# Matmuls into an unused accumulator bank, placed ahead of TensorE's waits in the first five tiles of the attention chains

## The chip, the cores and the metric

One core of a Trainium2 chip runs the whole program. The metric is the device time of one execution in microseconds (us). Three runs of the kernel before took 662.41, 661.42 and 665.02 us; the median is 662.41 us.

## What is computed

The reference is a decoder of two layers in float32 on 8 sequences (tiles) of 128 tokens with 128 features. Each of the six blocks is added to its own input, after a layer norm:

```
x = x + attn0(norm(x))        # 16 heads of 8, causal softmax, LoRA-merged weights
x = x + xattn0(norm(x), ctx)  # linear attention: features elu+1, running sum over tokens
x = x + ffn0(norm(x))         # 8 experts of 256, the best two of each token
x = x + attn1(norm(x))        # linear attention, 16 heads of 64, gated
x = x + xattn1(norm(x), ctx)  # 16 heads of 8, softmax under an input mask
x = x + ffn1(norm(x))         # 8 experts of 512, the best one of each token
```

The tiles depend on each other only in the expert blocks, where four tiles at a time are sorted by expert.

## The kernel before

A tile's block is a chain of small steps that go from engine to engine, and two chains are interleaved. In the code A1 is attn0, A2 xattn0, G3 and K3 the gate and the experts of ffn0, L4 attn1, A5 xattn1, G6 and K6 ffn1. The upper stream runs A1 on tiles 0 to 7 and then L4; the lower stream runs A2 and G3 on one tile after the other and then A5 and G6; a side stream runs the experts. While A1 works on tile t, A2 works on tile t-1. This work on A1 of tile t and A2 of tile t-1 is called a pair below; the pairs of t = 1, 2, 3, 4 take the time from about 42 to 166 us, and A1 of tile 0 runs alone before them.

Each engine has one order of steps, written out by hand (the strings of ORDER, read by `in_turn` from line 96 on): a digit names the stream whose next step is issued, and a step ends at a `yield`. An engine runs its steps strictly in that order, and a step that waits for a semaphore holds back all that is behind it.

TensorE's steps of A1 on a tile, in `pe_attention`, are: the transpose of the normed tile (line 1016), q and k (1032, 1038), v (1041), the scores for the row maximum in two halves (masks through 1063, scores 1068), the transpose of the negative maximum `nm` (1075, after the wait at 1073), the transposed scores in two halves (masks 1083, scores 1088, after the wait for `qa` at 1078), the weighted sum of v (`weigh`, 1051), the transposes of `yq` (1124, wait at 1122) and of `y` (1128, wait at 1127), and the output projection (1131). A2 has no maximum: it has scores (1105), a row sum (1115), `weigh`, and the same end. TensorE's order within a pair, from the maximum on, is: A1 `nm` transpose; A1 first half of the transposed scores; A2 scores; A1 second half; A2 row sum; A2 `weigh`; A1 `weigh`; A2 `yq` transposes; A1 `yq` transposes; A2 `y` transpose; A2 projection; A1 `y` transpose; A1 projection; then the gate's transpose (1138), and A1's line 1016 of the next tile.

The other engines: VectorE reduces the maxima (540), makes `nm` (544 to 549), `qa` (554), A2's weights (586) and `y` (559, 562, 595), adds the residual (600) and runs the layer norms (497 to 506) with two steps on GpSimd (415, 417); ScalarE takes q and k out of the accumulator (891), the exponentials (898), `yq` (910) and `yT` (913).

The accumulator has eight banks. A1 and L4 use 0 to 2, A2 and A5 use 3 to 5, the experts 6 and 7. Bank 7 also takes one product of the LoRA merge before tile 0. `ident_b` and `causal_b` are bfloat16 constants that lines 1063 use as well.

Of the kernel before, what the change touches and what calls it, by code (L numbers as in the profile page):

```python
# [115 lines left out]
def build(nc, ins, out):  # L116
    ctx = ExitStack()
    with ctx:
        def sb(name, shape, dt=F32):
            return ctx.enter_context(nc.sbuf_tensor(name, shape, dt))  # L120
# [21 lines left out]
        ident_b = sb("ident_b", [128, 128], BF16)  # L142
        ones_b = sb("ones_b", [128, 128], BF16)
        lower_tb = sb("lower_tb", [128, 128], BF16)
        causal_b = sb("causal_b", [T, NG, T], BF16)
# [5 lines left out]
        PS = ctx.enter_context(nc.psum_tensor("PS", [128, 8, 512], F32))  # L151
# [71 lines left out]
        A1 = attention("a1", None, 0, True, "w1", causal_b, causal_tb, False)  # L223
# [790 lines left out]
        def pe_xT(e, s, t):  # L1014
            e.wait_ge(s["xn_ready"], s["first"] + t + 1)
            e.transpose(PS[:, s["bank"], 0:T], s["xn"][:], ident).then_inc(s["xT_out"], 1)  # L1016
            yield

        def pe_attention(e, s, t):
            b0 = s["bank"]  # L1020
            n = s["first"] + t + 1
            yield from pe_xT(e, s, t)
            kvT = s["kvT"][:] if s["kv_ctx"] else s["xT"][:]
            if t == 0:
                e.wait_ge(s["load"], 16)
            if s is A5 and t == 0:
                e.wait_ge(input_masks_ready, 2 * NG)
            e.wait_ge(s["xT_ready"], n)
            if s["kv_ctx"] and t:
                e.wait_ge(F3["logits_ready"], t if s is A2 else B + t)  # L1030
            for g in range(NG):
                last = e.matmul(PS[:, b0 + 1, g * T:(g + 1) * T], s["wqk"][:, g, :], s["xT"][:], start=True, stop=True)  # L1032
            last.then_inc(s["q_out"], 1)
            yield
            if s["kv_ctx"]:
                e.wait_ge(s["kvT_ready"], t + 1)
            for g in range(NG):
                last = e.matmul(PS[:, b0 + 2, g * T:(g + 1) * T], s["wqk"][:, NG + g, :], kvT, start=True, stop=True)  # L1038
            last.then_inc(s["k_out"], 1)
            yield  # L1040
            last = e.matmul(PS[:, b0, 0:D], kvT, s["w"]["wv"], start=True, stop=True)
            if not s["soft"]:
                last = e.matmul(PS[:, b0, D:2 * D], s["xT"][:], s["w"]["wq"], start=True, stop=True)
            last.then_inc(s["v_out"], 1)
            yield


            def weigh(i):
                e.wait_ge(s["p_ready"], NI * (n - 1) + i + 1)
                for g in range(NG):  # L1050
                    last = e.matmul(PS[QUAD * g:QUAD * (g + 1), b0 + 2, i * T:(i + 1) * T], s["v"][:, NG * i + g, :],  # L1051
                                    s["p"][:, i, g, :], start=True, stop=True)
                if i == NI - 1:
                    last.then_inc(s["yq_out"], 1)

            if s["soft"]:
                e.wait_ge(s["split_ready"], 2 * n)
                e.wait_ge(s["v_ready"], n)
                for pair in ((0, 1), (2, 3)):
                    for i in pair:  # L1060
                        if i == 3:
                            e.wait_ge(s["max_ready"], NI * (n - 1) + 1)
                        e.matmul(PS[:, b0 + (1, 2, 0, 1)[i], :], ident_b[:], s["mask"][:].rearrange("p g k -> p (g k)"),
                                 start=True, stop=False, skip_group_check=True)
                    for i in pair:
                        bank, rows = b0 + (1, 2, 0, 1)[i], slice(QUAD * i, QUAD * (i + 1))
                        for g in range(NG):
                            last = e.matmul(PS[:, bank, g * T:(g + 1) * T], s["qks"][rows, g, :], s["qks"][rows, NG + g, :],  # L1068
                                            start=False, stop=True, skip_group_check=True)
                        last.then_inc(s["s_out"], 1)  # L1070
                    yield
                    yield
                e.wait_ge(s["nm_ready"], 2 * n)
                for g in range(NG):
                    last = e.transpose(PS[:, b0 + 2, g * T:(g + 1) * T], s["nm"][:, g].rearrange("p i s -> p (i s)"), ident)
                last.then_inc(s["nmT_out"], 1)
                yield
                e.wait_ge(s["qa_ready"], n)
                for pair in ((0, 1), (2, 3)):
                    for i in pair:  # L1080
                        if i >= 2:
                            e.wait_ge(s["p_ready"], NI * (n - 1) + i - 1)
                        e.matmul(PS[:, b0 + i % 2, :], ident_b[:], s["mask_t"][:].rearrange("p g q -> p (g q)"), start=True,  # L1083
                                 stop=False, skip_group_check=True)
                    for i in pair:
                        bank, rows = b0 + i % 2, slice(QUAD * i, QUAD * (i + 1))
                        for g in range(NG):
                            last = e.matmul(PS[:, bank, g * T:(g + 1) * T], s["qks"][rows, NG + g, :], s["qa"][rows, g, :],  # L1088
                                            start=False, stop=True, skip_group_check=True)
                        last.then_inc(s["st_out"], 1)  # L1090
                    yield
                    yield
                for i in range(NI - 1):
                    yield
            else:
                e.wait_ge(s["split_ready"], 2 * n)
                e.wait_ge(s["v_ready"], n)
                for i in range(NI):
                    bank, rows = b0 + (1, 2, 0, 1)[i], slice(QUAD * i, QUAD * i + SLOT)
                    if i == 2:  # L1100
                        e.wait_ge(s["qlow_ready"], n)
                    if i == 3:
                        e.wait_ge(s["p_ready"], NI * (n - 1) + 1)
                    for g in range(NG):
                        last = e.matmul(PS[:, bank, g * T:(g + 1) * T], s["qks"][rows, NG + g, :], s["qks"][rows, g, :],  # L1105
                                        start=True, stop=True)
                    last.then_inc(s["st_out"], 1)
                    yield
                    if i == 2:
                        yield  # L1110
                yield
                yield
                e.wait_ge(s["qrow_ready"], n)
                e.wait_ge(s["p_ready"], NI * (n - 1) + 3)
                e.matmul(PS[:, b0, 0:D], s["mask_t"], s["qrow"][:], start=True, stop=True).then_inc(s["z_out"], 1)
                yield
            if not s["soft"]:
                e.wait_ge(s["p_ready"], NI * (n - 1) + 2)
            for i in range(NI):
                weigh(i)  # L1120
            yield
            e.wait_ge(s["yq_ready"], n)
            for i in range(NI):
                last = e.transpose(PS[:, b0 + (0 if s["soft"] else 1), i * 128:(i + 1) * 128], s["yq"][:, i, :], ident)  # L1124
            last.then_inc(s["yb_out"], 1)
            yield
            e.wait_ge(s["y_ready"], n)
            e.transpose(PS[:, b0 + (1 if s["soft"] else 0), 0:T], s["y"][:], ident).then_inc(s["yT_out"], 1)
            yield
            e.wait_ge(s["yT_ready"], n)  # L1130
            e.matmul(PS[:, b0 + 2, 0:D], s["yT"][:], s["w"]["wo"], start=True, stop=True).then_inc(s["o_out"], 1)
            yield
# [261 lines left out]
```

## Time and profile before

| | |
|---|---|
| median of three runs | 662.41 us |
| the profiled execution | 661.81 us |
| its span, first to last instruction | 660.0 us |
| mean granted clock of TensorE, share of full speed | 0.826 |
| TensorE matmuls busy | 501.7 us (76%) |
| VectorE busy | 362.5 us (55%) |
| ScalarE busy | 234.9 us (36%) |
| GpSimd busy | 117.3 us (18%) |

The profiled execution is 1.8 us longer than its span, and 0.6 us under the median. Busy shares are means over stages with different limits. A matmul's end in the trace is modelled, and matmuls overlap, so a duration of one matmul is more than its step in a row of them. The granted clock is 1.0 for 2.4 GHz and 0.5 for 1.2 GHz; values between are means over a stretch.

### The profile page before, as it was taken

The page shows a single profiled execution, that of the slowest core. Times are in us where ns is not written, and L with a number is a line of the kernel's source. Part 1 is how long each engine was busy: PE and PEld are TensorE (multiplying, and loading weights), DVE is VectorE, ACT ScalarE, POOL GpSimd, SP SyncE. Part 2 cuts the span into 40 slices and gives each one's busy share as a digit, 9 for nine tenths or more (in the row PEclk, how much of TensorE's full clock was granted, in tenths as well). Part 3 has the DMA queues.
Part 4 walks back from the last instruction along what each step waited for, and adds up shares of the span by engine and source line. Part 5 has one row for each costly group of instructions (what it writes and reads, how often), then busy time and mean ns, then how long its engine had stood idle before and what let it go on. Part 6 is the DMA issues. An engine that isn't in the chain of part 4 may idle for free.

```text
span 660.0 us, 10570 instructions
## 1 busy us (share of the span) xinstructions
PE 501.7 (76%) x3879; PEld 383.7 (58%) x3904; DVE 362.5 (55%) x1057; ACT 234.9 (36%) x662; POOL 117.3 (18%) x226
## 2 busy tenths in 40 slices
PE   4677877868788988586899998787899996641661
PEld 2365656555557776455486777556587875421651
DVE  2327465565857585675768575676567474320111
ACT  1233424242425354332445454243444552120230
POOL 5010202020330010334210000603040203005002
PEclk9656767586768799778999999898899997655996
DMA  9900000000014233101312221100432410005451
GB/s 294 355 3 1 0 1 1 1 1 0 13 38 119 84 113 107 54 20 50 116 57 85 83 90 38 33 1 16 141 91 72 120 38 24 5 4 172 125 165 44
DMA packets 32884, 45.81 MB, mean 69 GB/s; under 512 B 3232, under 2 KB 24352, under 8 KB 32704
## 3 DMA queue, kind: packets, MB, share of 16 engines
q1 hardware_dynamic: 31040, 41.46, 20.1%
q0 software_dynamic: 1792, 3.67, 1.8%
q8 instruction: 31, 0.51, 0.3%
q14 instruction: 21, 0.17, 0.1%
HBM read 36.21 MB, written 8.91 MB: 68 GB/s over the span
## 4 chain that ended last, share of the span: by engine, by line
PE 53%; DVE 21%; DMA 9%; ACT 6%; issue 5%; POOL 4%; SPq 1%; POOLq 0%; DVEq 0%; ACTq 0%
PE PS L1032 5%; PE PS L1051 4%; PE PS L1253 4%; DVE a_mx L540 4%; PE PS L1038 4%; DMA w_ring<-in_w_dram 4%; PE PS L1088 4%; PE PS L1178 3%; PE PS L1083 3%; PE PS L1208 3%; PE PS L1250 3%; PE PS L1124 2%; DVE a_qks L515 2%; ACT a_p L898 2%; PE PS L1286 2%
## 5 line engine op out<-in xcount | busy, mean ns | idle before, releaser
L898 ACT ACTIVATE a_p<-PS 128x512 f32<-128x512 f32 x64 | 35.7, 595 | 97.0 <-PE PS L1088 96.9
L415 POOL TENSOR_TENSOR f_ve<-f_mv,f_eps 128x1 f32<-128x1 f32 x16 | 3.0, 188 | 352.6 <-DVE f_mv L501 352.6
L891 ACT ACTIVATE a_qk<-PS,in_w 128x128 f32<-128x128 f32 x192 | 53.8, 375 | 29.2 <-PE PS L1032 28.0
L1253 PE MATMUL PS<-in_w,a_xT 128*128 128x512 f32 x96 | 49.8, 613 | 4.0 <-DVE l_q L789 3.7
L540 DVE TENSOR_REDUCE a_mx<-PS 128x4 f32<-128x512 f32 x64 | 41.6, 682 | 10.6 <-PE PS L1068 10.1
L1051 PE MATMUL PS<-a_p,a_v 128*32 128x128 f32 x768 | 40.5, 363 | 2.5 <-ACT a_p L898 1.4
L1032 PE MATMUL PS<-a_xT,in_w 128*128 128x128 f32 x192 | 36.4, 350 | 3.5 <-ACT a_xT L879 3.2
L754 DVE TENSOR_SCALAR hidden<-PS,w_ring 128x128 f32<-128x128 f32 x44 | 12.3, 342 | 45.4 <-PE PS L1208 45.2
L462 POOL DMA_INDIRECT y_in<-f_ys,f_slot x24 | 23.8, 991 | 75.1 <-DMA f_ys<-y_out_sb 69.4
L1032 PEld LDWEIGHTS PS<-a_xT,in_w 128*128 128x128 f32 x192 | 32.1, 252 | 7.4 <-ACT a_xT L879 5.2
L1178 PE MATMUL PS<-xbT,w_ring 128*128 128x128 f32 x240 | 33.5, 283 | 3.0 <-DMA w_ring<-in_w_dram 1.5
L1051 PEld LDWEIGHTS PS<-a_p,a_v 128*32 128x32 f32 x768 | 26.9, 144 | 12.4 <-ACT a_p L898 8.2
L1166 PE MATMUL PS<-in_consts,xb_in 128*128 128x128 f32 x52 | 16.5, 317 | 23.0 <-DMA xb_in<-f_xs 17.3
L1178 PEld LDWEIGHTS PS<-xbT,w_ring 128*128 128x128 f32 x240 | 29.3, 191 | 7.1 <-issue 3.8
L1088 PEld LDWEIGHTS PS<-a_qa,a_qks 32*128 32x128 f32 x256 | 23.1, 247 | 17.0 <-issue 17.0
L1208 PE MATMUL PS<-xbT,w_ring 128*128 128x128 f32 x176 | 26.0, 293 | 8.8 <-DMA w_ring<-in_w_dram 5.5
L440 POOL DMA_INDIRECT f_xs<-xn_all,f_slot x24 | 24.8, 1035 | 34.3 <-DVE f_slot L663 18.4
L1208 PEld LDWEIGHTS PS<-xbT,w_ring 128*128 128x128 f32 x176 | 22.9, 202 | 13.2 <-DMA w_ring<-in_w_dram 9.0
L974 ACT ACTIVATE work<-work 128x512 f32<-128x512 f32 x32 | 20.3, 633 | 25.0 <-DVE work L782 24.9
L586 DVE TENSOR_TENSOR a_p<-PS,in_consts 128x512 f32<-128x512 f32 x32 | 20.7, 684 | 14.1 <-PE PS L1105 14.1
L1016 PE MATMUL PS<-in_consts,a_xn 128*128 128x128 f32 x32 | 11.8, 370 | 21.7 <-DVE a_xn L506 21.7
L924 ACT ACTIVATE xbT<-PS 128x128 f32<-128x128 f32 x52 | 14.5, 278 | 38.9 <-PE PS L1166 38.8
(180 smaller groups left out, 1143.6 us busy)
## 6 DMA issues: line engine op xcount, KB each, us to landing
w_ring<-in_w_dram SPq DMA_DIRECT2D x30, 384.0 KB, 3.0
w_ring<-in_w_dram SPq DMA_DIRECT2D x22, 514.0 KB, 3.6
f_ys<-y_out_sb SPq DMA_DIRECT2D x52, 64.0 KB, 1.5
xb_in<-f_xs SPq DMA_DIRECT2D x10, 320.0 KB, 5.3
in_w<-in_w_dram SPq DMA_DIRECT2D x1, 3072.0 KB, 13.2
f_xs<-xb_in SPq DMA_DIRECT2D x2, 960.0 KB, 9.9
in_w<-in_w_dram SPq DMA_DIRECT2D x2, 772.0 KB, 10.0
f_xs<-xb_in SPq DMA_DIRECT2D x2, 704.0 KB, 7.4
```

The lines of the kernel that those rows point to most:

```text
L440: e.indirect_dma_start(g["xs"], bass.IndirectOffsetOnAxis(ap=g["slot"][:, c, j:j + 1], axis=0), xn_all[:, t, :], None).then_inc(f["scatter ...
L462: e.indirect_dma_start(y_in[:, gather % GRING, c, :], None, g["ys"], bass.IndirectOffsetOnAxis(ap=g["slot"][:, c, j:j + 1], axis=0)).then_ ...
L540: e.tensor_reduce(s["mx"][:, i, :], PS[:, b0 + (1, 2, 0, 1)[i], :].rearrange("p (g k) -> p g k", g=NG), AX.X, ALU.max).then_inc(s["max_rea ...
L891: last = e.activation(s["qk"][:, a + g, :], PS[:, b0 + 1 + a // NG, g * T:(g + 1) * T], ACT.Identity, bias=s["w"]["bqk"][:, a + g:a + g + 1])
L898: e.activation(s["p"][:, i].rearrange("p g q -> p (g q)"), PS[:, b0 + i % 2, :], ACT.Exp, scale=float(HD) ** -0.5).then_inc(s["p_ready"], 1)
L1032: last = e.matmul(PS[:, b0 + 1, g * T:(g + 1) * T], s["wqk"][:, g, :], s["xT"][:], start=True, stop=True)
L1038: last = e.matmul(PS[:, b0 + 2, g * T:(g + 1) * T], s["wqk"][:, NG + g, :], kvT, start=True, stop=True)
L1051: last = e.matmul(PS[QUAD * g:QUAD * (g + 1), b0 + 2, i * T:(i + 1) * T], s["v"][:, NG * i + g, :], s["p"][:, i, g, :], start=True, stop=True)
L1088: last = e.matmul(PS[:, bank, g * T:(g + 1) * T], s["qks"][rows, NG + g, :], s["qa"][rows, g, :], start=False, stop=True, skip_group_check ...
L1178: last = e.matmul(PS[:, bank_of(m), at:at + T], w[:, at:at + 128], xbT[:, m % 2, :], start=True, stop=True)
L1208: last = e.matmul(PS[:, bank_of(m), at:at + T], w[:, at:at + 128], xbT[:, m % 2, :], start=True, stop=True)
L1253: last = e.matmul(PS[:, bank, :], s["xT"][:], w[:, u % 2 * HALF4:(u % 2 + 1) * HALF4], start=True, stop=True)
```

## The change

A new helper issues n matmuls of 128x128 by 128x512 in bfloat16 into bank 7. Nothing reads what they write, no semaphore is waited for or raised by them. It stands ahead of four waits: 4 matmuls ahead of the wait for `nm`, 2 ahead of that for `qa` (these two in A1 alone), 2 ahead of `yq` and 2 ahead of `y` (in A1 and A2). It acts in A1 on tiles 0 to 4 and in A2 on tiles 0 to 3: 10 matmuls in each of five tiles and 4 in each of four, 66 in all. A5, whose predecessor is another, is not touched.

```
+        def pe_fill(e, s, t, n):
+            if s["before"] is None and t < 5 or s["before"] is A1 and t < 4:
+                for _ in range(n):
+                    e.matmul(PS[:, 7, :], ident_b[:], causal_b[:].rearrange("p g k -> p (g k)"), start=True, stop=True)
...
+                pe_fill(e, s, t, 4)
                 e.wait_ge(s["nm_ready"], 2 * n)
...
+                pe_fill(e, s, t, 2)
                 e.wait_ge(s["qa_ready"], n)
...
+            pe_fill(e, s, t, 2)
             e.wait_ge(s["yq_ready"], n)
...
+            pe_fill(e, s, t, 2)
             e.wait_ge(s["y_ready"], n)
```

## Rows read from the trace of the kernel before

**Rows 1.** Page, 40 slices of the span: busy tenths, and granted clock in tenths.
```profile
PE   4677877868788988586899998787899996641661
...
PEclk9656767586768799778999999898899997655996
```

**Rows 2.** Page, chain that ended last: shares of the span by engine.
```profile
PE 53%; DVE 21%; DMA 9%; ACT 6%; issue 5%; POOL 4%; SPq 1%; POOLq 0%; DVEq 0%; ACTq 0%
```

**Rows 3.** Busy time in stretches: length, each engine (count), PEclk, DMA share, GB/s.
```profile
79.40:86.00 6.60, 4.72 (x39) 3.60 (x40) 6.47 (x15) 4.49 (x15) 0.00 (x0) 1.00 0.01 2
86.30:99.60 13.30, 11.72 (x109) 8.65 (x110) 7.42 (x16) 3.12 (x6) 0.00 (x0) 0.50 0.00 0
99.90:103.00 3.10, 2.02 (x12) 1.21 (x10) 1.91 (x9) 0.55 (x2) 0.27 (x2) 1.00 0.02 5
103.40:109.80 6.40, 5.28 (x23) 4.89 (x23) 1.71 (x8) 1.77 (x7) 2.66 (x8) 0.50 0.00 0
130.70:137.10 6.40, 3.55 (x22) 2.45 (x21) 3.67 (x18) 1.14 (x5) 2.10 (x7) 1.00 0.00 0
137.40:140.50 3.10, 3.10 (x16) 2.87 (x15) 0.85 (x3) 2.07 (x9) 0.93 (x3) 0.50 0.00 0
```

**Rows 4.** Chain of waits, 82 to 108 us: start, length, what.
```profile
88.29 0.66 DVE a_qa L554
...
88.99 1.04 PE PS L1083 x2
...
95.61 3.57 PE PS L1051 x64
99.18 1.38 PE PS L1124 x8
...
105.70 2.07 PE PS L1032 x8
```

**Rows 5.** Timeline, third A1 tile: start, length, instruction, count [idle before <- releaser].
```profile
87.09 1.12 PE L1075 MATMUL PS<-in_consts,a_nm 128*128 128x128 f32 x4 [2.11 <-DVE a_nm L549]
...
88.99 1.04 PE L1083 MATMUL PS<-causal_tb,ident_b 128*128 128x512 bf16 x2 [0.78 <-DVE a_qa L554]
...
91.11 1.08 ACT L898 ACTIVATE a_p<-PS 128x512 f32<-128x512 f32 x2 [6.98 <-PE PS L1088]
...
91.96 1.89 DVE L586 TENSOR_TENSOR a_p<-PS,in_consts 128x512 f32<-128x512 f32 x3 [1.71 <-PE PS L1105]
...
94.92 0.69 DVE L586 TENSOR_TENSOR a_p<-PS,in_consts 128x512 f32<-128x512 f32 x1 [1.07 <-PE PS L1105]
...
101.20 0.49 PE L1131 MATMUL PS<-in_w,a_yT 128*128 128x128 f32 x2 [0.37 <-ACT a_yT L913]
...
102.17 0.49 PE L1131 MATMUL PS<-in_w,a_yT 128*128 128x128 f32 x2 [0.37 <-ACT a_yT L913]
...
102.90 0.28 DVE L497 BATCH_NORM_STATS2 a_stat<-in_x 128x6 f32<-128x128 f32 x1
```

**Rows 6.** Timeline, later stretches whose granted clock is 1.0, TensorE.
```profile
357.24 0.59 PE L1063 MATMUL PS<-mask_b,ident_b 128*128 128x512 bf16 x2
...
363.79 0.38 PE L1083 MATMUL PS<-mask_tb,ident_b 128*128 128x512 bf16 x1
...
397.46 0.67 PE L1088 MATMUL PS<-a_qa,a_qks 32*128 32x128 f32 x8
```

**Rows 7.** Chain of waits, 250 to 255 us, granted clock 1.0.
```profile
252.03 1.01 PE PS L1051 x32
...
254.13 0.44 PE PS L1124 x4
```

**Rows 8.** Timeline, first A1 tile, TensorE: idle ahead of three of the places.
```profile
29.58 0.63 PE L1083 MATMUL PS<-causal_tb,ident_b 128*128 128x512 bf16 x1 [1.18 <-DVE a_qa L554]
...
36.68 1.12 PE L1124 MATMUL PS<-in_consts,a_yq 128*128 128x128 f32 x4 [0.72 <-ACT a_yq L910]
38.47 0.48 PE L1128 MATMUL PS<-in_consts,a_y 128*128 128x128 f32 x1 [0.68 <-DVE a_y L562]
```

## The prediction

> **What bounds the kernel now.** I read the page's slices first: TensorE is busy in most of them, and its granted clock is 0.5 to 0.8 in those up to about 200 us and near 1.0 in most from 215 to 560 us [rows 1]. The chain that ended last goes through TensorE for 53% of the span and through VectorE for 21% [rows 2]. Time is to be won where TensorE works at half clock and others wait for it. The table by stretches says where that is [rows 3]: in the pair of A1's third tile the clock is 1.0 from 79.4 to 86.0 us, 0.5 from 86.3 to 99.6, 1.0 from 99.9 to 103.0 and 0.5 from 103.4 to 109.8. The four pairs repeat this pattern. The low stretch of 13.3 us holds 11.72 us of TensorE work. The chain of waits says what that work costs: up to 88.95 us VectorE carries it, and from 88.99 to 100.86 us it is TensorE alone, ten pieces, of which the first and the two longest are shown [rows 4]. The timeline gives the waits: 2.11 us ahead of the `nm` transposes and 0.78 us ahead of the transposed scores [rows 5]. The `yq` transposes follow `weigh` with none (95.61 + 3.57 = 99.18, where they begin [rows 4]). So two of the four places stand in real waits, and two, in a pair, do not.
>
> **What one added matmul costs.** The kernel has this operation in lines 1063 and 1083. At clock 1.0 two take 0.59 us and one 0.38, a step of 0.21 [rows 6]; at 0.5 two take 1.04 [rows 5] and one 0.63 [rows 8], a step of 0.41. The 66 of them are 13.9 us of TensorE at the one level and 27 us at the other.
>
> **The first two places.** Four take 0.84 us (1.64 at half clock) of a wait of 2.11, two take 0.42 (0.82) of a wait of 0.78. VectorE ends both waits, and it doesn't wait for TensorE here: the add that makes `qa` starts at 88.29 only because the instruction before it on VectorE ends then [rows 4], and the `nm` transposes were through at 88.21 (87.09 + 1.12 [rows 5]). So the matmuls here cost 0 to 0.04 us, and `qa` still comes at 88.95. If the clock is low and `nm` early, the cover is gone and the price is what overhangs.
>
> What they bring is a clock that doesn't fall. It fell at 86 us after a stretch in which TensorE was busy 4.72 of 6.6 us [rows 3], and then stayed at 0.5 although TensorE was busy 11.72 of 13.3 us, with matmuls of 24 or 32 rows in much of it. With 1.26 of the 2.89 us of the two waits filled, by matmuls over all 128 rows, TensorE comes to the scores from work and not from idling. I take it that the clock then stays at 1.0 through the scores. The walk from 88.99 us at clock 1.0: two masks 0.43, so scores from 89.42, of which the first half is out after 0.33 more [rows 6]. ScalarE's first two exponentials take 1.08 [rows 5], 89.85 to 90.93; the fourth mask waits for that, and with 0.21 for it and 0.33 for half of the scores the third exponential starts at about 91.6 and the fourth ends at 92.7. VectorE's weights for A2, 1.89 for three and 0.69 for one [rows 5], run from 90.3 to 92.95. `weigh` of both takes twice 1.01 [rows 7] in place of 3.57 and starts at about 92.6, as its first parts need only the first weights: it ends at 94.65. Today it ends at 99.18. That is 4.5 us less for a pair. The bounds: if the clock falls as today, 0; if nothing but TensorE counted, half of the 10.19 us from 88.99 to 99.18, or 5.1. I take 4.5, as exponentials and weights set the rest.
>
> The Trainium skill (TensorE: Matmul & The Clock Gate, "Why this matters for your kernels") ties drops of the clock within a kernel to idle gaps of TensorE between bursts, and the gaps that it warns of are longer than any that stand here. By that rule filling gaps of 2 us or less would bring no clock; by it the sum would be that of the rival "only the delay". The trace differs from it: the clock fell at 86 us with 2.11 us as the longest idle time.
>
> **The last two places.** Let T be the end of `weigh`. Today A2's and A1's `yq` transposes, A2's `y` transpose, its projection, A1's `y` transpose and its projection end at 102.66 us (102.17 + 0.49 [rows 5]), or T + 3.5. With the change, at clock 1.0: two added 0.43, A2's transposes 0.44 [rows 7], two added 0.43, A1's 0.44, so T + 1.74; two added, T + 2.17. A2's `y` has long been ready then (its copy and its multiply end at about T + 1.5), so these are delay. A2's `y` transpose, ScalarE's copy and the projection begin as they do today one after the other: 0.33, 0.28 and small steps, so the projection starts at T + 2.86; behind its two matmuls (0.22) stand two added, to T + 3.51; A1's `y` transpose, copy and projection, again 0.33, 0.36 and 0.49, end at T + 4.7. That is 1.2 us later than today. The next tile of A1 waits for it: its norm starts on VectorE at 102.90 [rows 5], behind A1's residual, and leads to 105.70, where its q begins [rows 4]. So 1.2 us a pair is on the path. Below: if waits took up all of it, 0. Above: at half clock throughout, eight times 0.41 plus the slower transposes, 4.3. I take 1.2, since the clock is at 1.0 in this stretch already today [rows 3].
>
> **The tile alone and the rest.** A1's first tile runs at half clock. Its waits are 1.18 ahead of the transposed scores, 0.72 and 0.68 ahead of the last two places [rows 8]; two added at 0.82 overhang by 0.10 and 0.14, so 0.2 us is lost. Behind the pairs nothing is changed: the rest follows the attention chain and moves as a whole.
>
> **Sum.** A pair in which the clock holds gains 4.5 - 1.2 = 3.3 us. One in which it falls all the same loses 1.2 and 0.4 for added matmuls that still run at half clock, 1.6. The level doesn't change at a fixed place in the tile (it fell at 103 us in one pair's end, at 137 us only in another's [rows 3]), so I count three pairs of four as holding: 3 x 3.3 - 1.6 - 0.2 = 8.1 us. The profiled execution took 661.81 us, of which 660.0 is the span; less 8.1 it is 653.7, and as the median of the runs stands 0.6 above it, 654 us.
>
> **Rivals.**
> - Only the delay. The clock falls as today, because matmuls of 32 and 24 rows follow the filled waits, and busy time spent on them doesn't hold the level (11.72 of 13.3 us busy at 0.5 [rows 3] speaks for it; that full matmuls stand between them now speaks against). Its place is the last two places of the pairs, its price 1.6 us a pair, and it decides as soon as none of the four pairs keeps the clock: 4 x 1.6 + 0.2 = 6.6, 669 us. The rule of the skill leads here too.
> - The clock holds in one or two pairs alone. Then -3.3 + 3 x 1.6 + 0.2 = +1.7 or -6.6 + 3.2 + 0.2 = -3.2: 659 to 664 us. The same end comes if the experts' stages, whose loads are 9% of the chain [rows 2], give a part back.
> - The clock holds through the pause between pairs too. It did so once, from 130.7 to 137.1 us [rows 3], and fell just then, at 137.4. Then q and k of A1 would run at 1.0 in place of 0.5, half of 2.07 [rows 4] and about as much for k, 1.9 us a pair: 4 x 5.2 - 0.2 = 20.6, 641 to 642 us. Against it: in the 3 us between A1's projection and its next q TensorE has almost nothing to do, and nothing is added there.
>
> **How the numbers follow.** The forecast, three or four pairs holding (654 or 649 us), has a chance of 0.55; one or two pairs 0.2; only the delay 0.15; the pause bridged 0.1. The likeliest case alone spans 648 to 658 us. The range goes from 645, which takes in half of the bridged case, to 664, which takes in one pair holding; 669 stays out. A measurement of this kernel can tell about 0.5%, 3.3 us, from no change. Faster by more: the forecast, the bridged case and a quarter of the second, 0.70. Within: the rest of the second, 0.14. Slower: 0.16.
>
> **What would show it.** Right: granted clock 1.0 from the `nm` wait to the end of `weigh` in three pairs, `qa` no later than today after the maxima, `weigh` 64 in about 2 us, and its end some 4.5 us sooner after `qa`; A1's projection 4.7 us after it. Wrong: 0.5 in the stretch of the transposed scores, or added matmuls that hold up `nm` or `qa`; an end of the pair no later than today would show the price of the last two places too high.

## The result: half a per cent slower, with a faster clock

The changed kernel takes 664.47 us (median of 20 runs, 661.99 to 674.79) against 661.19 us for the kernel before (20 runs), a ratio of 1.0051 with a 95% interval from 1.0030 to 1.0072. Forecast were 654 us, a range of 645 to 664 and a gain. The time is half a microsecond outside the range, and the sign is wrong. Here and below, ratios compare the undisturbed executions alone, while medians take all of them.

| | before | after |
|---|---|---|
| profiled execution, us | 661.81 | 665.81 |
| its span, us | 660.0 | 664.0 |
| mean granted clock | 0.826 | 0.844 |
| TensorE matmuls busy, us | 501.7 | 517.2 |
| VectorE busy, us | 362.5 | 362.2 |

So the change raised the clock in the stretch that it aimed at, and still lost time. The mean over the whole execution says little by itself, as it lies between 0.814 and 0.855 in other executions of the kernel before. From 42 to 164 us, where the pairs are, it is 0.68 and 0.70 in two traces of the kernel before and 0.78, 0.84, 0.78 and 0.78 in four of the changed one. The page's slices after, against [rows 1]:

```profile
PE   3788787888788888687899998687899996641762
...
PEclk9767777878769998877999999898899997555997
```

Of the twelve slices up to about 200 us, six have a higher clock than before, five the same tenth and one (the ninth) a lower. The pair of A1's third tile shows where the clock rose. This is the table by stretches of the changed kernel (length, then busy time of TensorE's matmuls, its weight loads, VectorE, ScalarE and GpSimd with counts, granted clock, DMA share, GB/s):

```profile
77.80:84.50 6.70, 5.24 (x41) 3.42 (x40) 6.25 (x15) 3.58 (x11) 0.00 (x0) 1.00 0.01 2
84.70:87.90 3.20, 2.95 (x10) 1.22 (x10) 3.16 (x9) 0.00 (x0) 0.00 (x0) 0.50 0.00 0
88.10:91.30 3.20, 2.94 (x36) 2.20 (x34) 2.01 (x5) 1.65 (x4) 0.00 (x0) 1.00 0.00 0
91.50:94.70 3.20, 3.20 (x61) 2.93 (x64) 1.25 (x2) 0.91 (x2) 0.00 (x0) 0.50 0.03 5
94.90:101.50 6.60, 4.40 (x31) 2.57 (x23) 2.61 (x13) 1.43 (x4) 1.63 (x5) 1.00 0.00 0
101.70:108.40 6.70, 6.33 (x28) 6.01 (x29) 2.20 (x9) 2.73 (x10) 1.52 (x5) 0.50 0.00 0
```

Before, this pair had one low stretch of 13.3 us from `nm` to the end of `weigh` [rows 3]. Now the clock still falls at `nm` (84.7), in spite of the four matmuls ahead of it: they run right behind the last scores, from 82.77 to 83.81 us, and leave 1.15 us of the wait idle. It comes back at 88 us behind the two ahead of `qa` and the masks, holds through most of the scores, and falls again for `weigh` at 91.5. The head of the next tile, 101.7 to 108.4, is low as before.

The chain of waits of the same pair (start, length, what) prices it, against [rows 4, 5]. In the changed kernel line 1023 is the added matmuls, 1082 the `nm` transposes, 1091 and 1096 the masks and scores, 1057 `weigh`, 1133 and 1138 the `yq` and `y` transposes, 1141 the projection, 1038 the q of the next tile:

```profile
84.95 1.12 PE PS L1082 x4
86.07 0.85 PE PS L1023 x2
86.92 0.96 PE PS L1091 x2
...
91.61 3.46 PE PS L1057 x64
95.07 0.54 PE PS L1023 x2
95.61 0.44 PE PS L1133 x4
96.04 0.43 PE PS L1023 x2
...
96.91 0.43 PE PS L1023 x2
...
98.31 0.43 PE PS L1023 x2
...
99.21 0.50 PE PS L1141 x2
...
102.77 2.08 PE PS L1038 x8
```

The next `nm` transposes begin at 115.48 in this kernel and at 117.83 in the one before, so that the pair can be laid out from one to the next:

| stretch | before, us | after, us | difference |
|---|---|---|---|
| `nm` transposes to masks | 1.90 | 1.97 | +0.07 |
| masks to `weigh` | 6.62 | 4.69 | -1.93 |
| `weigh` | 3.57 | 3.46 | -0.11 |
| end of `weigh` to A1's projection done | 3.48 | 4.64 | +1.16 |
| pause, to the next q | 3.04 | 3.06 | +0.02 |
| q to the next `nm` | 12.13 | 12.71 | +0.58 |
| the pair | 30.74 | 30.53 | -0.21 |

Two microseconds are won from the masks to the end of `weigh`, and all but 0.21 are given back: 1.16 in the last two places, where the chain goes through the added matmuls themselves, and 0.58 in the next head, which now spends 5.7 us of itself at 0.5 (102.8 to 108.5) where it had spent 4.3 (105.7 to 110.0).

### The profile page after: what moved, and what is told of

It is laid out like the page before. It is cut to its first block, busy times and chain, and to the rows that moved or that the text cites. A ratio compares the mean times of both kernels' runs of the same rounds, so it can differ in the third digit from the quotient of the medians.

```text
span 664.0 us, 10727 instructions
## 1 busy us (share of the span) xinstructions
PE 517.2 (78%) x3970; PEld 388.2 (58%) x3970; DVE 362.2 (55%) x1057; ACT 235.1 (35%) x662; POOL 117.8 (18%) x226
## 4 chain that ended last, share of the span: by engine, by line
PE 54%; DVE 20%; DMA 9%; ACT 6%; issue 5%; POOL 4%; SPq 1%; POOLq 0%; DVEq 0%; ACTq 0%
PE PS L1038 5%; PE PS L1044 4%; DVE a_mx L540 4%; PE PS L1057 4%; PE PS L1263 4%; DMA w_ring<-in_w_dram 3%; PE PS L1188 3%; PE PS L1096 3%; PE PS L1218 3%; PE PS L1260 3%; PE PS L1091 3%; ACT a_p L898 2%; PE PS L1133 2%; PE PS L1023 2%; PE PS L1082 2%
## 5 line engine op out<-in xcount | busy, mean ns | idle before, releaser
L1038 PE MATMUL PS<-a_xT,in_w 128*128 128x128 f32 x192 | 39.3, 370 | 3.3 <-ACT a_xT L879 2.7
L1038 PEld LDWEIGHTS PS<-a_xT,in_w 128*128 128x128 f32 x192 | 35.0, 272 | 7.3 <-ACT a_xT L879 5.1
L1176 PE MATMUL PS<-in_consts,xb_in 128*128 128x128 f32 x52 | 16.5, 317 | 22.9 <-DMA xb_in<-f_xs 17.3
L525 DVE TENSOR_TENSOR a_v<-PS,in_w 128x128 f32<-128x128 f32 x24 | 7.0, 291 | 38.9 <-PE PS L1047 36.1
L1096 PEld LDWEIGHTS PS<-a_qa,a_qks 32*128 32x128 f32 x256 | 19.2, 208 | 15.0 <-issue 15.0
## 6 DMA issues: line engine op xcount, KB each, us to landing
in_w<-in_w_dram SPq DMA_DIRECT2D x1, 3072.0 KB, 13.3
```

## The experiments

The line numbers in the traces of the experiments are those of their own kernels. "Lead" is the end of A1's residual of tile 4 (about 164 us) in one trace, against the first trace of the kernel before; a minus is earlier. A second trace of the kernel before has -0.8 us, so a lead of less than 1 us says nothing.

**1. The tails and the waits apart.** The last two places are called tails, the first two waits.

```
 waits_only:   pe_fill(e, s, t, 4), (…, 2) ahead of nm, qa;   pe_fill(e, s, t, 0) ahead of yq, y
 tail_only:    pe_fill(e, s, t, 0) ahead of nm, qa;           pe_fill(e, s, t, 2) ahead of yq, y
```

> The added matmuls at the first two places alone (ahead of nm and qa), none ahead of yq and y. The trace of the changed kernel splits a pair against that of the kernel before: 2.0 us gained from qa to the end of weigh, 1.2 us lost in the last two places, 0.8 us lost in the next tile's head. If these are separate prices: the pair is 1.2 to 2.0 us shorter than 30.7, the chain 6 to 9 us ahead at 166 us, and the time 3 us or more under that of the changed kernel (658 to 661). If the pair comes back to 30.7 us whatever is taken from it: the chain is 1 to 3 us ahead at 166 us, and the time within 2 us of the kernel before.

> The added matmuls at the last two places alone (ahead of yq and y). Separate prices: the clock in the stretch from qa to the end of weigh is 0.5 as in the kernel before, each pair is 1.2 us or more longer than 30.7, the chain 5 to 7 us behind at 166 us, 666 to 669 us. If the pair comes back to its period: 30.7 us a pair, the chain within 2 us of the kernel before at 166 us.

Measured: waits_only 653.74 us, ratio to the kernel before 0.9885 (0.9852 to 0.9918), lead -7.4 us. tail_only 667.75 us, 1.0099 (1.0063 to 1.0136), lead +5.2 us. The same residual add on VectorE in three kernels, before, changed and waits_only (timeline: start, length, instruction):

```profile
163.75 0.29 DVE L600 TENSOR_TENSOR in_x<-PS,a_xb 128x128 f32<-128x128 f32 x1
```

```profile
161.11 0.29 DVE L600 TENSOR_TENSOR in_x<-PS,a_xb 128x128 f32<-128x128 f32 x1 [0.56 <-PE PS L1141]
```

```profile
156.39 0.29 DVE L600 TENSOR_TENSOR in_x<-PS,a_xb 128x128 f32<-128x128 f32 x1
```

Without the tails the change is a gain of 1.15%, more than the 658 to 661 us expected for separate prices; the tails alone cost 1.0%, as expected for them. The two don't simply add: 0.9885 x 1.0099 is 0.9983, 4.5 us below the 1.0051 of the changed kernel. Experiments 5 and 6 come back to those 4.5 us. tail_only's chain shows the pure delay, with `weigh` (1057) as slow as before and then the added matmuls:

```profile
96.11 3.44 PE PS L1057 x64
99.54 0.16 issue
99.70 0.38 PE PS L1023
...
103.69 0.50 PE PS L1141 x2
```

From the end of `weigh` to the projection's end it is 4.64 us, the figure of the changed kernel, and 1.16 more than before. Over its four pairs tail_only loses 5.0 us (+0.1 at the end of tile 0, +5.2 at 164 us), 1.26 a pair.

Where waits_only stands between the two levels is in its table by stretches:

```profile
75.00:85.10 10.10, 7.40 (x54) 4.92 (x54) 9.26 (x22) 4.89 (x16) 0.00 (x0) 1.00 0.01 2
85.30:95.30 10.00, 9.67 (x101) 7.42 (x102) 4.73 (x8) 2.77 (x5) 0.00 (x0) 0.50 0.01 2
...
105.70:119.20 13.50, 10.16 (x86) 7.02 (x88) 12.63 (x29) 6.06 (x18) 0.00 (x0) 1.00 0.00 1
119.40:122.60 3.20, 3.20 (x61) 2.62 (x64) 1.14 (x2) 1.08 (x2) 0.00 (x0) 0.50 0.02 5
```

In one pair (85 to 95 us) scores and `weigh` are low as before; in the next the clock holds through the scores and falls for `weigh` alone. So even here the forecast's "holds" is true in some pairs and for a part of the stretch; `weigh` takes 3.08 to 3.64 us in all four pairs.

**2. Is it the clock?** The matmuls of the first two places on 32 rows of their operands in place of 128, no tails.

```
-  e.matmul(PS[:, 7, :], ident_b[:], causal_b[:].rearrange(...), ...)
+  e.matmul(PS[:, 7, :], ident_b[0:32, :], causal_b[0:32].rearrange(...), ...)
```

> As waits_only (which took 653.7 us against 661.65 before), but each added matmul works on 32 rows of its operands in place of 128: the same columns, the same time on TensorE, a quarter of the array. Theory A (what the matmuls at the first two places bring is the granted clock, and for that they must be full matmuls): the clock falls to 0.5 ahead of qa and stays there to the end of weigh as in the kernel before, a pair is not shorter, and the time is 661 to 663. Theory B (any work in the waits keeps the clock, or the gain comes from something other than the clock): 652 to 656, as waits_only.

Measured: 663.9 us, 1.0028 (1.0003 to 1.0052), lead -0.3 us. The stretch from `nm` to the end of `weigh` in the pair of the third tile:

```profile
85.50:99.00 13.50, 11.96 (x108) 8.46 (x110) 7.85 (x16) 2.80 (x6) 0.00 (x0) 0.50 0.00 1
```

It is one low stretch of 13.5 us, as before, and nothing was gained, as theory A had it (0.9 us above its range); `weigh` takes 3.4 us or more in all four pairs. But the two kernels don't fill the waits alike. The two ahead of `qa` take the same time (1.03 us for two at half clock, against 1.06), while three of the four ahead of `nm` start while the last score matmuls, on 32 rows too, are still running, and leave 1.72 us idle where the full ones leave 1.14. So the experiment by itself leaves idle time as a rival. Two pairs in which the clock fell at almost the same place decide between them. In rows32's pair of the fourth tile it fell at 116.2 us, 0.5 us ahead of the `nm` transposes; in the fourth trace of the changed kernel (after_fourth, experiment 6) at 83.6 us, 0.4 us ahead of them. Timeline of both, rows32 first:

```profile
116.72 1.12 PE L1082 MATMUL PS<-in_consts,a_nm 128*128 128x128 f32 x4 [1.72 <-DVE a_nm L549]
117.77 1.03 PE L1023 MATMUL PS<-causal_b,ident_b 32*128 32x512 bf16 x2
...
119.70 1.12 PE L1096 MATMUL PS<-a_qa,a_qks 32*128 32x128 f32 x8
```

```profile
84.04 1.12 PE L1082 MATMUL PS<-in_consts,a_nm 128*128 128x128 f32 x4 [1.14 <-DVE a_nm L549]
84.94 1.06 PE L1023 MATMUL PS<-causal_b,ident_b 128*128 128x512 bf16 x2
...
86.90 0.70 PE L1096 MATMUL PS<-a_qa,a_qks 32*128 32x128 f32 x8
```

TensorE is then busy without a gap up to the scores in both. Behind the full matmuls the scores (1096) run at 1.0, behind those on 32 rows at 0.5. So what waits_only wins comes by the clock, and in this pair of traces the rows of the added matmuls make the difference, not the idle time. The Trainium skill (TensorE: Matmul & The Clock Gate, "Why this matters for your kernels") has idle gaps between bursts as what makes the clock drop within a kernel. The traces here show that this isn't all in this kernel: it stayed at 0.5 with TensorE busy 9.67 of 10.0 us (waits_only from 85.3 us).

**3. Which of the two waits, and can `weigh` be had as well?**

```
 nm_only:      waits_only with pe_fill(e, s, t, 0) ahead of qa
 hold_scores:  waits_only, and in the second half of the transposed scores
+                            pe_fill(e, s, t, 1)
                             e.wait_ge(s["p_ready"], NI * (n - 1) + i - 1)
```

> The four added matmuls ahead of nm alone (20 in all). In the traces of the changed kernel the clock was 0.5 from nm to qa even with them, and 1.0 in the stretch behind the two ahead of qa. If it is the two ahead of qa that bring the clock for the scores: most of the gain is gone, 659 to 662. If the four hold the clock by themselves: 653 to 657, as waits_only.

> waits_only with one added matmul more ahead of each of the two waits for the exponentials in A1's second half of the transposed scores (10 more in all, 5 tiles). In waits_only the clock falls to 0.5 within the scores, and weigh of both takes 3.6 us where it takes 2.0 at 1.0. If full matmuls between those of 24 and 32 rows hold the level: weigh near 2 us in most pairs, 1.2 to 1.7 us a pair less, 647 to 650. If the level falls all the same: the ten add their delay, at most 0.2 us each, 654 to 656.

Measured: nm_only 658.37 us, 0.9942 (0.9921 to 0.9962), lead -2.5 us: the four by themselves bring about half of waits_only, between the two cases expected. hold_scores 656.85 us, 0.9880 (0.9840 to 0.9919), lead -4.6 us: no more than waits_only. Its table says why:

```profile
87.30:90.40 3.10, 2.93 (x35) 2.24 (x36) 2.11 (x5) 1.41 (x3) 0.00 (x0) 1.00 0.00 0
90.70:93.80 3.10, 3.10 (x57) 2.60 (x60) 1.39 (x2) 1.06 (x2) 0.00 (x0) 0.50 0.02 5
```

The clock fell for `weigh` (90.7 to 93.8) as it did in the changed kernel, and `weigh` takes 3.41 to 3.64 us in all four pairs. One full matmul at each of two places among the small ones was not enough to hold it: the second of the two cases expected, a level that falls all the same.

**4. The pause between the pairs.** The head of a pair (A1's q and k) runs at 0.5 in most pairs of the traces so far, and TensorE has idle time ahead of it: 1.05 us ahead of the gate's transpose and 0.85 us ahead of A1's in the changed kernel.

```
 pause: waits_only, and
+            if s is A1 and 1 <= t < 5: pause_fill(e, 2)     # ahead of the wait in pe_xT
+            if f is F3 and t < 4:      pause_fill(e, 5)     # ahead of the wait in pe_gate
 pause_only:   the same two, with no matmuls at the change's own four places
 pause_longer: pause, with A1's t < 6 at the first two places and A1's t < 7, F3's t < 5 in the pause
 after_pause:  the changed kernel with its tails, and the same two
```

> waits_only with added matmuls in the pause between pairs: five ahead of the gate's wait for its normed tile (1.05 us of idle time in the changed kernel, five take 1.05 at clock 1.0) and two ahead of A1's transpose of the next tile (0.85 us idle), in four pairs, 28 more in all. If the clock then stays at 1.0 through A1's q and k: 1.0 us for 8 in place of 2.07, 1.5 to 1.9 us a pair less, 646 to 649. If it falls in the pause all the same: 654 to 657, more where the five run at 0.5 and overhang by 1 us.

> The kernel before with the added matmuls in the pause between pairs alone (28), none at the change's four places. In pause they were worth 7.9 us beside those at the first two places, which were worth 7.9 by themselves. If the two add up: 653 to 655. If the pause keeps its clock only because the pair ahead of it had it: 658 to 662.

> pause with the same for the next tile: the first two places in A1's tile 5 too, the pause in two tiles more. If the gain a pair goes on (16 us over four pairs and tile 0): 641 to 644. If it ends where the experts begin to fill TensorE: 645 to 647.

> All the added matmuls of the changed kernel and those of pause too. pause took 645.8 us, and the tails (yq and y) cost 1.2 us a pair in tail_only, where nothing else was added. If their price is delay whatever the clock does: 4 x 1.2 + 0.2 more than pause, 650 to 652. If they pay part of it back by the clock that they leave behind them: 645 to 648. If their price in the changed kernel (10 us against waits_only) comes from something else than delay: 654 or more.

| | median, us | ratio to before (95%) | lead, us |
|---|---|---|---|
| pause | 645.81 | 0.9768 (0.9744 to 0.9792) | -16.5 |
| pause_only | 654.98 | 0.9889 (0.9853 to 0.9924) | not compared |
| pause_longer | 649.38 | 0.9761 (0.9714 to 0.9808) | not compared |
| after_pause | 653.51 | 0.9874 (0.9852 to 0.9895) | -7.5 |

pause is 2.3% under the kernel before and 2.8% under the changed one: the version to keep. Pause and waits add up (0.9885 x 0.9889 = 0.9775 against 0.9768). A further tile (pause_longer) brings nothing that can be measured: its ratio is that of pause. The table of pause:

```profile
91.80:112.10 20.30, 15.78 (x118) 10.59 (x117) 14.71 (x44) 8.29 (x27) 3.34 (x9) 1.00 0.00 0
112.30:119.00 6.70, 6.42 (x75) 5.08 (x79) 3.26 (x5) 1.91 (x4) 0.00 (x0) 0.50 0.01 2
119.20:159.90 40.70, 31.56 (x286) 22.38 (x283) 31.12 (x103) 18.38 (x56) 8.41 (x20) 1.00 0.01 2
```

The clock goes through two pauses and two heads without a fall, 40.7 us at 1.0 in one run. In that stretch the chain has what the forecast walked through, a pair at 1.0 from its masks (1097) to the end of `weigh` (1063) and to A1's q (1044):

```profile
125.56 1.17 PE PS L1044 x8
...
137.68 0.60 PE PS L1097 x2
...
141.98 1.93 PE PS L1063 x64
```

From masks to the end of `weigh` it is 6.23 us, against 10.19 before and 5.66 in the forecast; q takes 1.17 us against 2.07 [rows 4]. It is one pair of the four: in the other three `weigh` takes 3.06 to 3.60 us, and its clock is 0.5 for most or all of it.

**5. Tile 0 alone, and the tails' price.**

```
 first_tile_only:  if s["before"] is None and t < 1:
 tail32:           the changed kernel, its tails on 32 rows: ident_b[0:32, :], causal_b[0:32]
```

> The added matmuls in A1's tile 0 alone (10 of the 66). In the trace of the changed kernel tile 0 ends 1.4 us sooner than in that of the kernel before, 2.5 us counted from its own scores. If gains add up: the chain 1 to 3 us ahead from 40 us on, and the time 1 to 3 us under the kernel before. If the pairs take the lead back, or what follows does: ahead at 40 us, not at 166 us or not at 300 us, and the time within 1 us of the kernel before or above it.

> The changed kernel, but the matmuls ahead of yq and y work on 32 rows in place of 128: the same time on TensorE, a quarter of the array; those ahead of nm and qa as they are. The tails' price, changed kernel against waits_only, was 10 us, of which the trace up to 166 us shows 3 to 5. If the price is the delay, wherever it is paid in the end: 661 to 666, as the changed kernel. If the work of the full matmuls is part of it (it changes where the granted clock falls behind them): under 659 where it harms, over 667 where it helps.

Measured: first_tile_only 661.34 us, 1.0002 (0.9980 to 1.0024), lead -1.7 us, which its trace keeps at 305 us (-1.6); the time doesn't show it, which is neither of the two cases expected. tail32 667.13 us, 1.0059 (1.0021 to 1.0096), lead +0.7 us. By time it can't be told from the changed kernel (1.0051); by trace it is 3 to 5 us behind it at 164 us. Its expectation took work on 32 rows to last the same, and in the tails it doesn't. The chain of tail32, at clock 1.0 behind a `weigh` that ends at 97.25 us:

```profile
97.25 0.53 PE PS L1023 x2
97.78 0.59 PE PS L1133 x4
...
102.30 0.50 PE PS L1141 x2
```

From the end of `weigh` to the projection's end this is 5.55 us, against 4.64 in the changed kernel: 0.91 a pair, 3.6 in four, which is most of what it is behind. So tail32 can't tell what the work of full matmuls in the tails does to the clock; that stays untested.

The full price of the tails is more than their delay: 10 us (waits_only to the changed kernel) and 7.7 us (pause to after_pause, at 653.51 between the cases expected), where 1.2 us a pair and 0.2 us make 5. The delay is a half to two thirds of it.

**6. What becomes of the lead.** In its first trace the changed kernel is 2.6 us ahead at 164 us and 4.0 us behind at the end.

> The changed kernel once more, for a second trace. Theory A (the filled pairs end at a fixed period, and what follows loses): the pairs again 30.7 us apart, the attention chain 2 to 3 us ahead of the kernel before at 166 us, and the loss behind 200 us again, 3 to 6 us, at the same places (a low granted clock in the stretch near 248 us, where the kernel before has 1.0). Theory B (the loss behind 200 us is chance: a load that took longer, a level that fell elsewhere): the chain 2 to 3 us ahead at 166 us and still ahead by 1 us or more at 300 us; then the time is at or under that of the kernel before.

> The changed kernel a third time, for its trace alone. Behind 166 us the two traces so far lose 5.7 and 3.5 us against the kernel before, at 231 us (a load that took 4.5 us in place of 3.1) and near 248 us in the one, from 261 to 285 us in the other, both times where the granted clock is 0.5. If the clock is what takes the lead back: ahead by 1 to 5 us at 166 us, and again a loss of 3 us or more in the stretch from 200 to 310 us, with more time at 0.5 there than the kernel before (27 us). If it is chance: no loss there.

> The changed kernel a fourth time, for its trace. If its pairs settle in a fixed place against the clock's changes: nm of the pairs within 0.3 us of 84.6, 115.1 and 145.9 us as in two of the three traces, and a loss from 166 us to the end of 5 us or more. If not: another place, as in one of the three, and a loss of 3 to 4 us.

> The kernel before once more, for a second trace. If its stretch from 200 to 310 us is the same from execution to execution (27 us at clock 0.5, loads as before), each loss of the changed kernel there is its own; if it varies by 2 us or more, one trace against one says little there.

> The kernel without the tails a second time, for its trace. Its first lost 3 us of 7.4 behind 166 us, its timed median none. If the loss behind 166 us is the changed kernel's own: here 0 to 2 us. If any kernel that comes early there loses: 3 us or more.

after_again took 663.68 us, 1.0049 (1.0019 to 1.0079); the last four have one time each, 666.78, 665.91, 660.15 and 656.91 us. From the residual adds of the traces, in us against the first trace of the kernel before:

(before_look is the second trace of the kernel before, after_again to after_fourth are traces of the changed kernel.)

| trace | at 164 us | at 305 us | at 587 us | end of span |
|---|---|---|---|---|
| changed | -2.6 | +2.5 | +3.1 | +4.0 |
| after_again | -4.7 | -2.1 | -1.1 | -0.8 |
| after_third | -2.7 | -1.5 | +0.1 | +5.0 |
| after_fourth | -3.6 | -2.1 | -1.0 | +4.1 |
| before_look | -0.8 | -0.8 | -1.5 | -1.6 |
| waits_only | -7.4 | -4.0 | -4.1 | -4.3 |
| waits_again | -6.8 | -7.0 | -5.9 | -4.9 |
| pause | -16.5 | -18.3 | -17.0 | -16.3 |

The lead at 164 us is there in all four traces of the changed kernel, 2.6 to 4.7 us. What it loses behind, 3.9 to 7.7 us, is lost at two places, and neither is the same from trace to trace. The two traces of the kernel before keep their distance from one another to within 0.8 us over the whole span. From 164 to 305 us the changed kernel loses 1.2 to 5.1 us. The first trace has a load there that ends at 231 us and takes 4.53 us in place of 3.10, and the clock at 0.5 from 248 to 255 us; the third and the fourth don't. The other three have no more time at 0.5 from 166 to 310 us (38 to 42 us) than the kernel before (45 and 42), so what they lose here, 1.2 to 2.6 us, isn't explained. In the last experts, from 587 us on, the third and fourth lose 5 us, the first 0.9 and the second 0.3. There the clock is low. The table by stretches of the kernel before and of after_third:

```profile
620.00:660.00 40.00, 18.00 (x130) 15.04 (x128) 5.72 (x20) 8.03 (x31) 3.81 (x4) 0.87 0.38 115
```

```profile
620.00:660.00 40.00, 24.19 (x139) 20.64 (x138) 5.10 (x18) 8.77 (x32) 3.70 (x4) 0.76 0.38 113
```

In the chain of after_third the experts' first product, line 1218, alternates between the two levels, at places where the kernel before has 1.1 to 1.2 us from 618 us on:

```profile
623.33 2.05 PE PS L1218 x8
...
628.24 1.14 PE PS L1218 x8
...
640.36 2.05 PE PS L1218 x8
```

The pairs did settle at one place in three of four traces (`nm` transposes at 84.9, 115.4 to 115.5 and 146.1 to 146.2 us in two, 0.8 to 1.0 us earlier in a third), as theory A of after_again had it; 30.7 us a pair is not fixed, though, as after_again has one of 27.3, and the place doesn't decide what is lost: after_fourth, the earlier one, loses 7.7 us where 3 to 4 were expected. A kernel that comes early need not lose all of it: waits_only keeps 4.3 of 7.4 us, waits_again 4.9 of 6.8 and pause 16.3 of 16.5. So what the tails cost beyond their delay is lost behind the pairs, where waits_only and waits_again lose 3.1 and 1.9 us and the changed kernel 3.9 to 7.7. Shown is where the changed kernel loses its lead, and that the clock is low there in the last experts of two traces and near 248 us of one. Why the clock falls there more often than in the kernel before isn't shown: the added matmuls end 430 us ahead of the last experts, and a difference in when the work arrives is the only one that is known. That stays open.

## Why the prediction was wrong

- *The bound.* Right: TensorE at half clock from `qa` to `weigh`, with others waiting. When the clock held (one pair of pause), 10.19 us became 6.23.
- *What one costs.* Right: steps of 0.43 for two at 1.0 and 0.85 at 0.5, on the chain of the changed kernel.
- *The first two places cost 0 to 0.04 us.* Nearly: 0.07 us, because the clock fell ahead of the `nm` transposes and the two ahead of `qa` ran at 0.5.
- *"The clock then stays at 1.0 through the scores", 4.5 us a pair.* This is the step that failed. In three of the four traces the level fell at the `nm` transposes or just ahead of them in every pair, came back for the scores, and fell for `weigh`: in the pair laid out above, the term was 2.0 us in place of 4.5. The size of the walk was near (4.0 measured where the clock held). Its condition, 1.0 up to the end of `weigh`, was met from the masks on in one pair of the sixteen (after_again, where `weigh` takes 1.95 us from 91.57). The sign that spoke against it stood in the forecast's own rival: matmuls of 24 and 32 rows left TensorE busy and the clock low.
- *The last two places cost 1.2 us a pair.* Right as the delay: 1.16. Over all, the tails cost 6 us alone, 7.7 beside the pause and 10 beside the first two places; what goes beyond 5 us of delay is lost behind the pairs, and why isn't shown.
- *Nothing between the pairs.* Missed: the next head ran 1.4 us longer at 0.5 and cost 0.58 us a pair. The forecast's third rival saw the pause as worth 1.9 us a pair and let it be, since nothing was added there; it was worth as much by itself as the first two places (1.1% and 1.15%), and experiment 4 took it.
- *"The rest moves as a whole."* Failed as well, and this turned the sign: 3 to 5 us of lead at 164 us became a loss of 3.3 us in the medians.
- *Three pairs of four.* The right count for the forecast's meaning was none in three traces and at most one in the fourth, which is its rival "only the delay" in sign, though not in mechanism: the clock did rise in the scores, the delay and the next head ate most of that gain, and the rest was lost behind the pairs.

## What to carry to other kernels

In this kernel, matmuls added for the clock paid where TensorE really idled, and nowhere else: the same operation was worth 1.15% in two waits, 1.1% in the pause between tiles, and cost 1% where it stood in front of work that was ready. Before such a change, read for each place the idle time in front of it from the timeline, not from the fact that the code has a wait there. A gain counted on a clock that "holds" should be walked for each stretch with the work that stands in it, since a TensorE that was busy on a quarter of its rows or columns (scores and `weigh`) mostly ran at 0.5 here. And a control that changes one property of the added work can change another with it: on 32 rows the added matmuls ran beside others in one place and took longer in the other.

## What the runs showed of the hardware

TensorE stayed at 0.5 while busy 11.96 of 13.5 us, with 32-row matmuls added at the first two places, and the same number of 128-row matmuls brought the clock back at 88 us in the changed kernel. Three of four matmuls on 32 rows started while score matmuls on 32 rows were still running (rows32 at 84 us), where the same four on 128 rows took their turn behind them. A stretch of 40.7 us at 1.0 was reached with 28 matmuls in the pauses, some 6 us of TensorE's time, beside the 30 in the first two places. Two of four traces of one kernel lost 5 us in the last experts, some 430 us behind the change and in code that it doesn't touch, with a granted clock of 0.76 and 0.79 from 620 to 660 us where two traces of the kernel before have 0.87 and 0.85.
